# Mixed values of two tiles transposed at once, last products on halves of the array's rows, best two logits from a sorted list

## The edit

- The mixed values go to a buffer of their own, `mixed`, with 64 values per tile. Two tiles' values are one 128x128 transpose: the even tile lands on partitions 0 to 63, the odd one on 64 to 127. High and low parts are two buffers. Tiles 6 and 7, with a transpose, a copy and a low part each before, share one.
- The rows of the last weights stand on both halves of the partitions (`f1B` is repacked twice for that). The last products are three per tile on 64 rows, issued in turn for the two tiles. Tile 7's two halves go around tile 6's product.
- The gates of 8 logits use `max` (a sorted list of the best eight) per tile, and `match_replace` of the first two by a mark, in place of the differences, comparisons and sum. The gate of 4 logits stays.

```diff
+        listed = sb("listed", [P, HALF, E + 6])
+        marked = sb("marked", [P, HALF, E + 6])
+        best = sb("best", [P, HALF, 4, E])
...
         gatedT1 = sb("gatedT1", [P, N])
-        mixedT = sb("mixedT", [P, N], F32R)
+        mixed = sb("mixed", [P, TILES, ER4])
+        mixedT = pair("mixedT", [P, N // TPB])
...
+        def halves(tiles):
+
+            return slice(tiles[0] * ER4, (tiles[-1] + 1) * ER4)
...
+                nc.gpsimd.tensor_copy(dst, src[:, :, :, :].rearrange("p e j r -> p j e r")).then_inc(repacked, 1)
+
+            repack("c0A", c0A_sb, c0A_er[:, :, :, :])
+            repack("f0B", f0B_sb, f0B_er[:, :, :, :])
+            repack("c1B", c1B_sb, c1B_er[:, :, :, :])
+            for h in range(TPB):
+                repack("f1B", f1B_sb, f1B_er[:, :, h, :, :])
...
             def mixed_T(name, tiles):
                 t = take(name)
-                nc.scalar.copy(mixedT[0:ER4, tokens(tiles)], t[0:ER4, 0:len(tiles) * P]).then_inc(hi_ready, 1)
+                nc.scalar.copy(mixedT[0][:, halves(tiles)], t[:, 0:len(tiles) * ER4]).then_inc(hi_ready, 1)
...
-            def emit(i):
-                act.wait_ge(y_done, i + 1)
+            def emit(i, n=None):
+                act.wait_ge(y_done, n or i + 1)
                 nc.scalar.copy(out_sb[:, i, :], y_bank(i)[:, :]).then_inc(y_out, 1)
...
             act.wait_ge(lo_ready, split_count("f0B"))
             t = take("f1B")
-            free("f1B", nc.scalar.activation(o4(BT_full[0:ER4, :]), cols(t[0:ER4, :], P), ACT.Copy, scale=FFN_SCALE))
+            free("f1B", nc.scalar.activation(o4(BT_full[:, :]), cols(t, P), ACT.Copy, scale=FFN_SCALE))
             act.wait_ge(emptied[fill_bank("f1B")], copied_count("f1B"))
-            nc.scalar.copy(f1BT_hi2[ER4:P, :], BT_full[0:ER4, :])
-            nc.scalar.copy(f1BT_hi2[0:ER4, :], BT_full[0:ER4, :]).then_inc(hi_ready, 1)
+            nc.scalar.copy(f1BT[0][:, :], BT_full[:, :]).then_inc(hi_ready, 1)
             exps(E, HALVES[1])
             gated_T("a1", HALVES[1])
...
             emit(3)
             emit(4)
-            mixed_T("m6", [6])
-            mixed_T("m7", [7])
+            mixed_T("m2", GROUPS[2])
             emit(5)
-            emit(6)
+            emit(6, 8)
             act.wait_ge(y_done, 9)
             nc.scalar.copy(out_sb[:, 7, D // 2:D], cbank[1][:, 0:D // 2]).then_inc(y_out, 1)
...
-                    if each or k == n - 1:
-                        last.then_inc(gated_ready, 1)
+                last.then_inc(gated_ready, 1)
+
+            def gate8(tiles, w, log_at, h_at, biased):
+
+
+                n = len(tiles)
+                lg = listed[:, 0:n, 0:E]
+                sh = shifted[:, 0, 0:n, :]
+                pk = picked[:, 0, 0:n, :]
+                banks = [(k, cbank[tiles[k] // TPB][:, 0:TPB * w].rearrange("p (t n) -> p t n", n=w))
+                         for k in range(0, n, TPB)]
+                for k, b in banks:
+                    if biased:
+                        at = count(nc.vector.scalar_tensor_tensor(
+                            out=lg[:, k:k + TPB, :], in0=lang_hit[:, tiles[k]:tiles[k] + TPB, :], scalar=LANG_BIAS,
+                            in1=b[:, :, log_at:log_at + E], op0=ALU.mult, op1=ALU.add))
+                    else:
+                        at = count(nc.vector.tensor_copy(lg[:, k:k + TPB, :], b[:, :, log_at:log_at + E]))
+                yield
+                dve.wait_ge(dve_step, at)
+                for k in range(n):
+                    at = count(nc.vector.max(best[:, k, 0, :], lg[:, k, :]))
+                yield
+                dve.wait_ge(dve_step, at)
+                nc.vector.tensor_tensor(sh, lg, best[:, 0:n, 0, 0:1].to_broadcast([P, n, E]),
+                                        ALU.subtract).then_inc(shifted_ready, 1)
+                for k in range(n):
+                    at = count(nc.vector.match_replace(marked[:, k, :], best[:, k, :, 0:2], listed[:, k, :], CHOSEN))
+                yield
+                gates_done[0] += 1
+                dve.wait_ge(exp_ready, gates_done[0])
+                dve.wait_ge(dve_step, at)
+                at = count(nc.vector.scalar_tensor_tensor(out=pk, in0=marked[:, 0:n, 0:E], scalar=CHOSEN, in1=expd[:, 0, 0:n, :],
+                                                          op0=ALU.is_equal, op1=ALU.mult))
+                yield
+                dve.wait_ge(dve_step, at)
+                at = count(nc.vector.reduce_sum(total[:, 0, 0:n], pk, axis=AX_X))
+                yield
+                dve.wait_ge(dve_step, at)
+                at = count(nc.vector.reciprocal(inv[:, 0, 0:n], total[:, 0, 0:n]))
+                yield
+                dve.wait_ge(dve_step, at)
+                for k in range(n):
+                    b = banks[k // TPB][1]
+                    last = nc.vector.scalar_tensor_tensor(
+                        out=gated[:, tiles[k], :].rearrange("p (e r) -> p e r", r=R),
+                        in0=pk[:, k, :].unsqueeze(2).to_broadcast([P, E, R]), scalar=inv[:, 0, k:k + 1],
+                        in1=b[:, k % TPB, h_at:h_at + ER].rearrange("p (e r) -> p e r", r=R),
+                        op0=ALU.mult, op1=ALU.mult)
+                last.then_inc(gated_ready, 1)
 
             def x1T_half(h):
 
...
@@ -595,24 +651,26 @@
                 low_T(name, gatedT[1][:, s], gatedT[0][:, s], len(tiles) * P)
 
             def mixed_low(name, tiles):
-                s = tokens(tiles)
-                low_T(name, mixedT[ER4:P, s], mixedT[0:ER4, s], len(tiles) * P, ER4)
+                s = halves(tiles)
+                low_T(name, mixedT[1][:, s], mixedT[0][:, s], len(tiles) * ER4)
 
             def gate0(h):
                 dve.wait_ge(log0_done, h + 1)
-                yield from gate(0, HALVES[h], E, N0, ER, 0)
+                dve.wait_ge(listed_made, 2)
+                yield from gate8(HALVES[h], N0, ER, 0, False)
 
             def gate1(g):
                 dve.wait_ge(log1_done, g + 1)
-                yield from gate(0, GROUPS[g], E, NQ, ER, 0, True)
+                yield from gate8(GROUPS[g], NQ, ER, 0, True)
 
             def gate2(g, slot=0):
                 dve.wait_ge(mid_done, g + 1)
-                yield from gate(slot, GROUPS[g], E4, NQ, ER + E + ER4, ER + E, False, g > 0, g == 2)
+                yield from gate(slot, GROUPS[g], E4, NQ, ER + E + ER4, ER + E, False, g > 0)
 
             nc.vector.memset(gatedT1[:, 0:P], 1.0).then_inc(warm_made, 1)
+            nc.vector.memset(best[:, :, :, :], ABSENT).then_inc(listed_made, 1)
+            nc.vector.memset(listed[:, :, :], ABSENT).then_inc(listed_made, 1)
             nc.vector.memset(ids_f[:, :], 0.0).then_inc(setup_step, 1)
-            nc.vector.memset(f1BT_lo[ER4:P, :].bitcast(F32), 0.0).then_inc(f1B_padded, 1)
             dve.wait_ge(consts_made, 3)
             nc.vector.tensor_copy(part_f[:, :], part_i[:, :]).then_inc(setup_step, 1)
             nc.vector.tensor_copy(expert_f[:, :], expert_i[:, :]).then_inc(setup_step, 1)
...
@@ -666,10 +724,9 @@
             nc.vector.tensor_copy(out_sb[:, 1, :], y_bank(1)[:, :]).then_inc(tile1_out, 1)
             mixed_low("m1", GROUPS[1])
             interleave(last2)
-            mixed_low("m6", [6])
-            mixed_low("m7", [7])
-
-            dve.wait_ge(y_done, 8)
+            mixed_low("m2", GROUPS[2])
+
+            dve.wait_ge(y_done, 7)
             nc.vector.tensor_copy(out_sb[:, 7, 0:D // 2], y_bank(7)[:, 0:D // 2]).then_inc(tile7_left_out, 1)
 
...
@@ -762,9 +819,15 @@
                                             start=True, stop=True, skip_group_check=True)
                 last.then_inc(log0_done, 1)
 
-            def gated_T(name, n, tiles, rows=ER):
+            def gated_T(name, n, tiles):
                 pe.wait_ge(gated_ready, n)
-                done(name, transposes(fill(name), len(tiles), lambda k: gated[:, tiles[k], 0:rows]))
+                done(name, transposes(fill(name), len(tiles), lambda k: gated[:, tiles[k], :]))
+
+            def mixed_T(name, n, tiles):
+
+                pe.wait_ge(gated_ready, n)
+                done(name, transposes(fill(name), len(tiles) // TPB, lambda k: mixed[:, tiles[TPB * k]:tiles[TPB * k] + TPB, :]
+                                      .rearrange("p t n -> p (t n)")))
 
             def x1T(h, chunks):
...
@@ -813,19 +876,23 @@
                         nc.tensor.matmul(b[:, at:at + P], xT[:, c, i * P:(i + 1) * P], ident[:, :],
                                          is_transpose=True, start=(at == 0), stop=False, skip_group_check=True)
 
-            def y(g, tiles):
-
-                pe.wait_ge(f1B_padded, 1)
-                for i in tiles:
-                    pe.wait_ge(lo_ready, split_count(f"m{g}" if g < 2 else f"m{i}"))
-                    s = slice(i * P, (i + 1) * P)
-                    n = D if i < 7 else D // 2
-                    for at in range(0, D, n):
-                        b = y_place(i, at // P)[0][:, 0:n]
```

(62 more changed lines are left out.)

## The computation

```python
# layer 0: adapter by batch row (c0), then base product and 2 of 8 experts (f0)
t  = (x @ c0B[id].T) @ c0A[id].T
pr = softmax(t @ f0Wr.T); combine = best two of pr, divided by their sum
x1 = x + t @ f0W.T + f0b + 2 * sum_e combine[e] * (t @ f0A[e].T) @ f0B[e].T
# layer 1: 2 of 8 experts with a bias of 5 on the row's language (c1), then 2 of 4 experts (f1)
lg = x1 @ c1Wr.T + 5 * onehot(id1); gates = softmax over the best two of lg
u  = x1 @ c1W.T + 2 * sum_e gates[e] * (x1 @ c1A[e].T) @ c1B[e].T
l4 = u @ f1Wr.T; g4 = softmax over the best two of l4
out = x1 + 4 * sum_e g4[e] * (u @ f1A[e].T) @ f1B[e].T      # rank 16 each
```

## Where the time went without the edit

| | |
|---|---|
| time, median of 3 executions | 70.0 us (69.94 to 70.03) |
| profiled execution: own time | 70.08 us |
| profiled execution: span | 68.2 us |
| granted TensorE clock, mean | 0.997 |
| PE busy | 63.8 us (94% of the span), 404 instructions |
| DVE busy | 44.1 us (65%), 147 instructions |
| ACT busy | 29.6 us (43%), 64 instructions |
| POOL busy | 3.9 us (6%), 16 instructions |
| chain that ended last | PE 93%, ACT 1% |

### Its profile

How to read it: one execution, slowest core, us unless ns; L and a number is a source line. 1 busy time by engine, 2 the same in 40 slices (tenths; PEclk the granted TensorE clock), 3 DMA queues, 4 the chain that set the end, 5 groups by cost and what they waited for, 6 DMA issues and landing times.

```text
span 68.2 us, 1139 instructions
## 1 busy us (share of the span) xinstructions
PE 63.8 (94%) x404; PEld 57.3 (84%) x404; DVE 44.1 (65%) x147; ACT 29.6 (43%) x64; POOL 3.9 (6%) x16
## 2 busy tenths in 40 slices
PE   3999999999999999999999999999999999999900
PEld 3988999788999998888789999888998989796800
DVE  4106974990479860573797845999689869976410
ACT  0707994990689519589110003103010322557720
POOL 4500003000004300000000000000000000000000
PEclk9999999999999999999999999999999999999998
DMA  0899999999992000000000000000000000076674
GB/s 0 270 379 263 352 327 267 312 433 399 275 254 37 0 0 0 0 0 10 10 0 0 0 0 0 0 0 0 0 0 0 10 0 0 0 289 240 239 294 167
DMA packets 7329, 8.24 MB, mean 121 GB/s; under 512 B 4036, under 2 KB 4296, under 8 KB 7196
## 3 DMA queue, kind: packets, MB, share of 16 engines
q1 hardware_dynamic: 6892, 7.52, 35.2%
q10 hardware_dynamic: 432, 0.66, 2.7%
HBM read 6.07 MB, written 2.10 MB: 120 GB/s over the span
## 4 chain that ended last, share of the span: by engine, by line
PE 93%; ACT 1%; issue 0%; DVE 0%
PE c L787 16%; PE t L698 12%; PE c L698 7%; PE w L708 7%; PE w L712 7%; PE w L716 7%; PE w L877 5%; PE w L744 4%; PE c L761 3%; PE c L708 3%; PE c L712 3%; PE c L716 3%; PE w L813 3%; PE c L813 3%; PE c L797 3%; PE w L827 1%
## 5 line engine op out<-in xcount | busy, mean ns | idle before, releaser
L787 PE MATMUL c<-Q,xT 128*128 128x204 f32 x64 | 11.9, 337 | 0.0
L787 PEld LDWEIGHTS c<-Q,xT 128*128 128x128 f32 x64 | 10.9, 190 | 0.1
L332 ACT ACTIVATE expd<-shifted 128x32 f32<-128x32 f32 (+2 forms) x8 | 1.8, 220 | 11.1 <-DVE shifted L550 11.1
L575 DVE SCALAR_TENSOR_TENSOR gated<-picked,inv,c 128x128 f32<-128x128 f32 (+1 forms) x24 | 6.4, 322 | 0.2
L698 PE MATMUL t<-ident,gated 128*128 128x128 f32 (+1 forms) x24 | 4.2, 277 | 0.0
L364 ACT CAST gatedT_hi<-t 128x512 fp32r<-128x512 f32 x2 | 1.2, 585 | 6.9 <-PE t L698 6.9
L698 PEld LDWEIGHTS t<-ident,gated 128*128 128x128 f32 (+1 forms) x24 | 2.8, 130 | 1.6 <-DVE gated L575 1.0
L744 PE MATMUL w<-gatedT 128*128 128x128 f32 x12 | 2.9, 435 | 1.1 <-DVE gatedT L613 1.1
L589 DVE SCALAR_TENSOR_TENSOR xT<-c,bcol,xT 128x512 f32<-128x512 f32 x4 | 2.9, 747 | 1.5 <-PE c L716 1.5
L877 PE MATMUL w<-ppT,c1W_sb 128*128 128x68 f32 x32 | 3.7, 274 | 0.0
L877 PEld LDWEIGHTS w<-ppT,c1W_sb 128*128 128x128 f32 x32 | 3.7, 192 | 0.0
(11 more groups left out here) (151 smaller groups left out, 152.2 us busy)
## 6 DMA issues: line engine op xcount, KB each, us to landing
out_dram<-out_sb SPq DMA_DIRECT2D x7, 256.0 KB, 2.0
f0W_sb<-in_L_ffn_W_base_dram SPq DMA_DIRECT2D x1, 1024.0 KB, 7.2
x_sb<-in_x_dram SPq DMA_DIRECT2D x1, 1024.0 KB, 7.9
c1W_sb<-in_L_cond_W_dram SPq DMA_DIRECT2D x1, 1024.0 KB, 11.1
x_sb<-in_x_dram ACTq DMA_DIRECT2D x2, 256.0 KB, 3.9
x_sb<-in_x_dram SPq DMA_DIRECT2D x2, 256.0 KB, 4.4
c0B_sb<-in_L_cond_B_dram SPq DMA_DIRECT2D x1, 256.0 KB, 3.1
c0A_sb<-in_L_cond_A_dram SPq DMA_DIRECT2D x1, 256.0 KB, 8.1
```

The lines of the kernel that those rows point to most:

```text
L575: last = nc.vector.scalar_tensor_tensor(out=gated[:, tiles[k], 0:e * R].rearrange("p (e r) -> p e r", r=R), in0=pk[:, k, :].unsqueeze(2).t ...
L787: last = nc.tensor.matmul(cbank[i // TPB][:, o:o + NQ], xT[:, c, i * P:(i + 1) * P], Q[:, c, :], start=(c == 0 and i % TPB == 0), stop=(c ...
```

## Expected

TensorE was taken to bound the kernel up to its last products (93% of the chain of waits). An earlier last gate, then three rounds ending near 64.15 us instead of 64.42, gave about 0.25 us less: 69.75 us, range 69.2 to 70.7.

## On the chip

Change in run time: +1.3%.

The changed kernel takes 70.97 us (median) against 69.97 us before: slower, ratio 1.0133, 95% interval 1.0112 to 1.0154. In a later comparison on another occasion the ratio was 1.0093 (1.0070 to 1.0117). One of the four executions of the changed kernel in the first comparison ran in a slower state, 74.12 us; the ratio leaves it out, and the median of the other three is 70.94 us. The profiled execution took 70.79 us with a span of 69.0 us, against 70.08 and 68.2 us before.

The account below looks back on a forecast made before the run.

Parts of the forecast that it names:

- neighbours on different halves of the rows overlap: Last products on TensorE: 24 passes instead of 16, overlapping in pairs, so 12 pass times, four fewer.
- the point that releases the last gate comes 0.33 us earlier: Last group's middle products on TensorE: three transposes fewer ahead of them, so they come about 0.33 us earlier.
- the last transpose starts when its values are ready: Tail: last gate's values ready at about 62.45 us, not 62.78; transpose, copy and low half took 0.90 us.
- the last three rounds take 0.24 us each: End of TensorE's work: three rounds from about 63.4 us to near 64.15, where tile 6 ended at 64.42 before.
- the sorted lists are even and off the path: VectorE's gates of eight logits: operations of 0.28 us go, as many small ones per tile come; roughly even.
- The way to the slower side that was named: Half-row products run one after another: end 2.5 us later, 72.5 us; slower in all had chance 0.30.
- The smaller way: Sorted lists cost more than the differences, holding up later groups' gates by some tenths; no chance of its own.

## Afterwards

### Why the prediction was wrong

The forecast was a gain of 0.25 us, to 69.75 us (range 69.2 to 70.7), and the kernel became slower, 70.97 us. **The main cause is the change of TensorE between its 128-row and its 64-row form.** With the last products put on all 128 rows, the same rounds in the same order (the odd tiles' products left out, both tiles added into the even one), the stretch from the residual transposes to the last transpose shrank from 7.38 to 6.51 us, and the ratio to the kernel before fell from 1.0133 (1.0093 in a second comparison) to 0.9970. That is 0.87 us for three trips out and back, 0.29 us each. One trip more, with no work added, cost 0.32 us. The granted clock was 1.00 throughout this stretch.

- **That neighbours on different halves of the rows overlap: right.** Two products of a pair start within 0.01 us of each other, and a round takes 0.23 us, as one full pass did. The Trainium skill, "TensorE: Matmul & The Clock Gate", Part 3, says that products in distinct row groups run at once; the trace agrees, with 61.39 and 61.39 us.
- **That the point that releases the last gate comes 0.33 us earlier: wrong, and the step that failed.** It came 0.31 us later (60.02 against 59.71 us). The sum counted transposes and rounds and had no term for the half-row products standing between transposes and products on all rows. Only the work up to the residual transposes gained, 0.28 us. Between them and that point lie two trips, which cost more than that. Of the three saved transposes that the step counted, two stand ahead of a gate that TensorE has to wait for, and brought only 0.07 us of the 0.28. The Trainium skill, "TensorEngine Tiling (Array Packing)", section Key Properties, says that changing the tiling mode drains TensorE. The trace agrees: weight loads held back 0.17 us on the way in and 0.37 us on the way out, with no semaphore named, part of it behind products still running.
- **That the last transpose starts when its values are ready: wrong.** They were ready at 62.74 us, but TensorE, late by its form changes and with tile 7's residual transposes still ahead in its order, came to it at 63.22. It then stood 0.68 us for copy and low half, as foreseen in kind. With the last transpose moved ahead of tile 7's residual transposes the wait was 0.24 us and tile 6's copy started 0.40 us earlier (0.34 in a second pair of traces); side by side the two ratios were 1.0040 and 1.0093. This is a second, smaller loss, and mending it left the kernel no faster than before.
- **That the last three rounds take 0.24 us each, some 0.75 us: too small.** From the start of the first to tile 6's copy it took 1.00 us (64.17 to 65.17), with the products on 128 rows too. The two passes before had taken 0.74 us (63.70 to 64.44). The first round, 0.34 us to the next, and the end of the last one are longer than a round between others.
- **That the sorted lists are even and off the path: wrong in the small.** They made a gate of two tiles 0.28 us shorter (1.67 against 1.95 us), and TensorE had been waiting for the second group's gate (its next weight load stood 0.30 us for it). The lists alone gave a ratio of 0.9961 (0.9930 to 0.9993).
- **The way to the slower side that was named** was half-row products running one after another, 72.5 us. They did not, and the kernel became slower for another reason. The smaller way, that the sorted lists hold up the gates, did not come true either.

The parts add up from the first mixed transpose, at 52.04 us in both traces, to tile 6's output copy: 0.28 us gained ahead of the residual transposes (0.21 with the sorted lists alone), 0.87 us lost to the form changes, and 0.14 us lost in the rest (9.33 us from the residual transposes to the copy, 8.46 with the products on 128 rows, 8.32 before). That makes 0.73 us later, which is what the traces show. The rest is a gain and a loss. With the products on 128 rows the last transpose started 0.59 us sooner behind the residual ones than tile 7's transpose had before (6.51 against 7.10 us), but from it to tile 6's copy it took 1.95 us against 1.22. So even without form changes the saved passes and transposes brought no more than the lists alone, by the ratios 0.9970 and 0.9961. The medians of the changed kernel and the one before differ by 1.0 us in the first comparison and 0.7 in the second.

### What to carry to other kernels

Half-row products run side by side and save passes, but count each entry into the 64-row form and each return as a cost of its own, here 0.29 us per round trip against 0.23 us for a saved pass: by these figures an island between transposes has to save at least two passes to gain, and each of the three that counted here saved one. Count what is hidden in a tail before merging its steps: one transpose for two tiles saves 0.11 us, but in the written order nothing was left to fill the wait behind it, 0.68 us. A serial gate between two TensorE stages may be on the path for one group even where the chain of waits shows TensorE at nearly every step (93% here, with a weight load that stood 0.30 us for the gate); transposes saved ahead of such a wait mostly lengthen it.

### What was not expected of the hardware

A trip to 64-row products and back cost 0.29 us on the mean of three, 0.32 us for the one added. A sorted list (MAX8) of eight logits for two tiles took 0.24 us on VectorE, and a mark (value load and replace) about 0.15 us per tile, against 0.28 us each for differences and comparisons over two tiles; the gate with the list has more instructions, on fewer values each, and was 0.28 us shorter for two tiles. Why leaving the 64-row form shows a longer gap before the weight load (0.37 us) than entering it (0.17 us) was not tested.
